# Two attention layers as one stream of 80 pairs, with the first layer's closing in stages

### What is the reference?

```python
def layer0(x, ctx, bbox, w):                     # B, S, D, C = 4, 256, 160, 256; ctx has 1601 rows
    q = heads(x @ w_q)
    k, v = heads(ctx[:, :-8] @ w_k), heads(ctx[:, :-8] @ w_v)
    text = softmax(q @ k.T / sqrt(8)) @ v
    ip = softmax(q @ heads(ctx[:, -8:] @ w_k_ip).T / sqrt(8) + mask(bbox)) @ heads(ctx[:, -8:] @ w_v_ip)
    return merge(text + ip) @ w_out + b_out + x

def layer1(x, ctx, spatial, w):                  # x is layer 0's output
    q = heads(x @ W_q)
    k, v = heads(ctx[:, :-4] @ W_k), heads(ctx[:, :-4] @ W_v)
    probs = softmax(q @ k.T / sqrt(8))
    sem = l2norm(probs @ ctx[:, :-4]) @ l2norm(ctx[:, -4:]).T
    ip_probs = softmax(q @ heads(ctx[:, -4:] @ W_k_ip).T / sqrt(8) + 0.5 * sem) * spatial
    return merge(probs @ v + ip_probs @ heads(ctx[:, -4:] @ W_v_ip)) @ W_out + b_out + x
```

### What does the change do?

Both layers form one stream of 80 steps, fully unrolled, with pairs ordered batch by batch. The score banks rotate over a list of all fills of the stream. Batch b's closing in layer 0 and its queries for layer 1 run as seven stages, one at the end of each of steps 10(b+1)+1 to 10(b+1)+7; each stage is one more fill in the rotation. The cutting of the queries into parts goes to GpSimd, in four steps, and the parts are sent to DRAM some steps later. Layer 1's token products, weights and constants are made and loaded in the prologue. The exponents of layer 1 pass through a ring of three tiles, their two float16 parts share the space of layer 0's exponents, and the values are placed in two halves, left and right of the context, so that consecutive pairs can use the same batch. The second layer's `close` stays as it was.

```diff
+STAGES = ("pT", "o", "oT", "y", "xT", "q", "sc")
+STAGE0 = 1
+CUT_AT = STAGE0 + STAGES.index("q")
+def stage_at(s):
+    j = s % PAIRS - STAGE0
+    b = s // PAIRS - 1
+    return (b, STAGES[j]) if 0 <= b < B and 0 <= j < len(STAGES) else None
+def fills_of(s):
+    ...
+    if stage_at(s):
+        fills.append(("stage",) + stage_at(s))
+    return fills
+FILL_ORDER = [fill for s in range(-2, 2 * G) for fill in fills_of(s)]
+FILL_PLACE = {fill: at for at, fill in enumerate(FILL_ORDER)}
@@ build
-                attend(nc, K, L, layer, KS[layer], QS[layer], VS, ps_x, ps_y, ps_t, ps_v, ps_n)
-                close(nc, K, L, layer, banks, out if layer else None)
+        attend(nc, K, LS, KS, QS, VS, ps_x, ps_y, ps_t, ps_v, ps_n)
+        close(nc, K, LS[1], banks, out)
@@ prepare, the last batch
-                        load_pair(sp, K, L, 0, KS[0], QS[0], 0, 0, first=True)
+                        for s in range(RING):
+                            load_pair(sp, K, KS, QS, s)
@@ attend
-            return (ps_x, ps_y, ps_t)[p % 3]
+        def bank(*fill):
+            return (ps_x, ps_y, ps_t)[FILL_PLACE[fill] % 3]
@@ attend, TensorE
+                def wait_free(*fill):
+                    place = FILL_PLACE[fill] - 3
+                    ...
+                    kind, a, c = FILL_ORDER[place]
+                    if kind == "max":
+                        pe.wait_ge(chunk_max, 8 * a + c + 1)
+                    elif kind == "stage":
+                        pe.wait_ge(stage_out[c], a + 1)
+                    ...
+                def stage(b, name):
+                    wait_free("stage", b, name)
+                    ps = bank("stage", b, name)
+                    if name == "pT":
+                        for u in range(NH):
+                            last = turned_chunks(ps, LS[0]["sc"][:, NH * b + u, :], u)
+                    elif name == "o":
+                        pe.wait_ge(stage_out["pT"], b + 1)
+                        ...
+                    elif name == "q":
+                        pe.wait_ge(stage_out["xT"], b + 1)
+                        ...
+                    last.then_inc(stage_made[name], 1)
-                steps(pe, step)
+                for s in range(-2, 2 * G + 1):
+                    for p in range(FILLS):
+                        ...
+                    if stage_at(s):
+                        stage(*stage_at(s))
@@ attend, ScalarE, layer 1
+                    if layer:
+                        turn = NE * (s - G) + e
+                        at_least(act, low_done, turn - EXPS + 1)
+                        dst = ring[:, turn % EXPS, 0:w]
```

More of the change, by code:

```diff
@@ L98, in build @@
+        vcut = K["late"][:, 0:VCUT].rearrange("p (g c t n) -> p g c t n", g=PAIRS, c=2, t=NT)
+        vaug = K["late"][:, VCUT:LATE].bitcast(F32).rearrange("p (g t i n) -> p g t i n", g=PAIRS, t=NT, i=2)
+        LS = []
         for layer in range(2):
[L99 to L126, removed]
-                attend(nc, K, L, layer, KS[layer], QS[layer], VS, ps_x, ps_y, ps_t, ps_v, ps_n)
-                close(nc, K, L, layer, banks, out if layer else None)
@@ new lines, in build @@
+        with ExitStack() as st:
+            L = LS[0]
+            L.update(parts=(sbuf("qp0", [P, 3, U * P], BF16, st), sbuf("qp1", [D - P, 3, U * P], BF16, st)),
+                     no_max=sbuf("no_max", [MROWS * H, U * P], BF16, st), mask=sbuf("mask", [P, U, 1, IP[0]], F32, st),
+                     vaug=vaug, vcut=vcut,
+                     sent=[st.enter_context(nc.semaphore(f"sent_{m}")) for m in range(2)])
+            e32 = sbuf("e32", [P, NT, C], F32, st)
+            ctx_loaded = st.enter_context(nc.semaphore("ctx_loaded"))
+            queries(nc, K, LS, banks, w, consts, QS, (x, ctx_in, e32, ctx_loaded, bbox, spatial))
+            prepare(nc, K, L, banks, ctx_in, w, e32, ctx_loaded, KS, QS, VS)
@@ L390, in batch @@
                         rows = min(P, TXT[1] - t * P)
-                        for which, dst, src in v_pieces(n, t, rows):
+                        for which, dst, src in v_pieces(n, b, t, rows):
                             last = nc.scalar.activation(dst[0], src, ACT.Copy, scale=scales[0:rows, which:which + 1].bitcast(F32))
@@ L518, in batch @@
                         dve.wait_ge(vh_done, NT * b + t + 1)
[L519 to L523, removed]
+                        for which, dst, src in v_pieces(n, b, t, rows):
+                            last = nc.vector.scalar_tensor_tensor(out=dst[1], in0=src,
+                                                                  scalar=scales[0:rows, which:which + 1].bitcast(F32),
+                                                                  in1=dst[0], op0=ALU.mult, op1=ALU.subtract)
                         last.then_inc(freed[n % 8], 1)
@@ L623, in _ @@
+                sp.wait_ge(padded, 6 * (P // R1 - 1))
+                load(N["wq"][1][0:R1], w["wq"][1][P:D], N["second_in"])
+                sp.wait_ge(blank, 1)
+                for rows in QSS:
+                    load(rows[:, 0:MROWS].rearrange("h r b q -> h r (b q)"), no_max[:], L["sent"][0])
                 for m in range(2):
@@ L629, in _ @@
                         load(dst, parts[m][:, part, :], L["sent"][m])
-                    if layer and m == 0:
-                        load_pair(sp, K, L, layer, KS, QS, 0, 0, first=True)
             @block.tensor
             def _(pe):
-                if first:
-                    pe.wait_ge(first_in, 16 * (3 + B))
-                    for c in range(2):
-                        last = pe.transpose(banks[7][:, c * B * IP[0]:(c + 1) * B * IP[0]], tokens[:, c * P:(c + 1) * P],
-                                            K["ident"][0:B * IP[0], 0:B * IP[0]])
-                    last.then_inc(ip_turned, 1)
+                pe.wait_ge(first_in, 16 * (3 + B))
+                for c in range(2):
+                    last = pe.transpose(banks[7][:, c * B * IP[0]:(c + 1) * B * IP[0]], tokens[:, c * P:(c + 1) * P],
+                                        K["ident"][0:B * IP[0], 0:B * IP[0]])
+                last.then_inc(ip_turned, 1)
                 for u in range(U):
@@ L655, in _ @@
                 pe.wait_ge(loaded, 16 * NLOAD)
-                if layer:
-                    pe.wait_ge(sq_done, 1)
-                    for c in range(2):
-                        last = pe.matmul(banks[0][:, P:P + B * n], ones[:], sq[:, c], start=(c == 0), stop=(c == 1))
-                    last.then_inc(sq_made, 1)
                 for i, (a, b) in enumerate(CH):
@@ L664, in _ @@
                                          start=(c == 0), stop=(c == 1))
+                pe.wait_ge(ip_in, 16 * 6)
+                for i, (a, b) in enumerate(CH):
+                    for c in range(2):
+                        last = pe.matmul(banks[i][0:b - a, B * n:B * (n + n1)], wki1[:, c, a:b], K["ipT"][:, c, :, tok1],
+                                         start=(c == 0), stop=(c == 1))
+                pe.wait_ge(sq_done, 1)
+                for c in range(2):
+                    last = pe.matmul(banks[0][:, B * (n + n1):B * (n + 2 * n1)], ones[:], sq[:, c], start=(c == 0), stop=(c == 1))
                 last.then_inc(kip_made, 1)
-                pe.wait_ge(rep_done, 1)
+                pe.wait_ge(rep_done, 2)
                 pe.wait_ge(q_done, 2)
@@ L672, in _ @@
                                              start=(c == 0), stop=(c == 1))
+                    for c in range(2):
+                        last = pe.matmul(banks[2 + b][0:H * n1, 2 * D:3 * D], ip_rep1[:, c, b, :], wvi1[:, c, :], start=(c == 0), stop=(c == 1))
                     last.then_inc(bv_made, 1)
@@ new lines, in attend @@
+        CH = ((0, P), (P, D))
+        R1 = D - P
+        RC = token_rows(0)
+        whole = sbuf("whole", [P, 2, NT * 2 * S], F32)
+        pe32 = whole[:].rearrange("p n (t q) -> p n t q", t=NT)
+        halves = [whole[:, n].bitcast(F16).rearrange("p (c t q) -> p c t q", c=2, t=NT) for n in range(2)]
+        ph, pl = [halves[n][:, 0] for n in range(2)], [halves[n][:, 1] for n in range(2)]
+        ring = K["late"][:, 0:2 * EXPS * 4 * S].bitcast(F32).rearrange("p (r t q) -> p r t q", r=EXPS, t=2)
@@ L880, in _ @@
-                for s in range(1, RING):
-                    load_pair(sp, K, L, layer, KS, QS, 0, s)
-                load_v(0, 0)
-                sp.wait_ge(L["sent"][1], 16 * 6)
-                if not layer:
-                    sp.wait_ge(L["v_sent"], 16 * 2 * B)
-                    send_cut_v(sp, VSs, L, B - 1)
-                with sp.Fori(1, G // 4, 1) as k:
-                    for o in range(4):
-                        load_v(k, o - 3)
-                        load(k, o)
-                for s in range(G - 3, G):
-                    load_v(0, s)
@@ L893, in _, with load_v @@
-                if not layer:
-                    sp.wait_ge(L["v1_sent"], 16 * B)
+                    if layer_of(s) and s % PAIRS == 0:
```

(220 more changed lines are left out.)

803 lines of the change are left out of this document (398 added, 405 removed).

### What did one profiled run look like?

The page is one execution under the profiler, slowest core; times in us unless marked ns, Lnnn a source line. Parts: engine busy times, 40 slices in busy tenths (PEclk is TensorE's granted clock), DMA queues, the critical chain, the costliest instruction groups (busy, mean ns, idle before and its releaser), DMA issues. The chain is left out here.

```text
span 1598.4 us, 37267 instructions
## 1 busy us (share of the span) xinstructions
PE 1458.5 (91%) x12870; PEld 908.1 (57%) x12870; DVE 1150.7 (72%) x1679; ACT 1064.9 (67%) x1892; POOL 179.0 (11%) x328
## 2 busy tenths in 40 slices
PE   6799779999999998499999999999999999999995
PEld 4455423333333335177677776767677777777774
DVE  4888778888888854777677776777677776777625
ACT  2465458888888872467677776767676776767752
POOL 4643300000000002000000000000000000000000
PEclk9899969999999999599999999999999999999996
DMA  5267741122111201201101011001110011101000
GB/s 150 89 184 205 190 121 49 48 54 53 49 48 48 54 15 52 72 23 29 29 24 26 23 28 30 24 22 27 29 28 24 20 28 30 28 19 29 6 1 17
DMA packets 79631, 80.93 MB, mean 51 GB/s; under 512 B 28248, under 2 KB 66764, under 8 KB 79516
## 3 DMA queue, kind: packets, MB, share of 16 engines
q1 hardware_dynamic: 79516, 79.20, 18.5%
HBM read 50.39 MB, written 28.75 MB: 50 GB/s over the span
## 5 line engine op out<-in xcount | busy, mean ns | idle before, releaser
L1160 DVE TENSOR_TENSOR pl<-pe,ph 128x1024 f16<-128x1024 f32 (+1 forms) x280 | 319.4, 1141 | 96.4 <-ACT ph L1092 94.1
L1089 ACT ACTIVATE pe<-ps_x 128x1024 f32<-128x1024 f32 x240 | 245.9, 1025 | 130.4 <-PE ps_x L979 125.9
L1145 DVE TENSOR_REDUCE mx<-ps_y 128x2 f32<-128x800 f32 (+2 forms) x240 | 235.9, 983 | 121.5 <-PE ps_y L931 119.7
L1015 PE MATMUL ps_v<-eh,ph 128*128 128x269 f16 x1040 | 292.9, 282 | 0.0
L1015 PE MATMUL ps_n<-eh,ph 128*128 128x269 f16 x1040 | 290.6, 279 | 0.0
L1092 ACT CAST ph<-pe 128x1024 f16<-128x1024 f32 (+1 forms) x280 | 275.6, 984 | 8.9
L1018 PE MATMUL ps_v<-eh,pl 128*128 128x269 f16 x960 | 268.6, 280 | 4.3 <-issue 4.3
L1017 PE MATMUL ps_v<-el,ph 128*128 128x269 f16 x960 | 269.7, 281 | 0.0
L1017 PE MATMUL ps_n<-el,ph 128*128 128x269 f16 x960 | 268.0, 279 | 0.0
L1018 PE MATMUL ps_n<-eh,pl 128*128 128x269 f16 x960 | 267.0, 278 | 0.0
L1145 DVE TENSOR_REDUCE mx<-ps_t 128x2 f32<-128x800 f32 (+2 forms) x240 | 235.5, 981 | 17.5 <-PE ps_t L931 15.4
(11 more groups left out here) (314 smaller groups left out, 1887.5 us busy)
## 6 DMA issues: line engine op xcount, KB each, us to landing
v_cols<-vcut SPq DMA_DIRECT2D x4, 1690.0 KB, 13.9
vb<-v_cols SPq DMA_DIRECT2D x40, 169.0 KB, 2.3
e<-in_ctx SPq DMA_DIRECT2D x4, 1536.0 KB
kb<-k_parts SPq DMA_DIRECT2D x80, 74.9 KB
kb<-k_parts SPq DMA_DIRECT2D x80, 74.7 KB
k_parts<-kp SPq DMA_DIRECT2D x12, 400.0 KB
vb<-v_cols SPq DMA_DIRECT2D x40, 117.0 KB, 2.0
qb<-q_parts SPq DMA_DIRECT2D x160, 25.0 KB
```

Source lines behind the costliest of these rows:

```text
L1015: pe.matmul(ps, hi, eh, start=(t == 0), stop=False)
L1089: nc.scalar.activation(dst, src, ACT.Exp, scale=SCALE).then_inc(exp_done, 1)
L1145: nc.vector.tensor_reduce(mx[:, (o + d) % 2, c, :], scores_bank(p)[:, :, 0:w], AX.X, ALU.max).then_inc(chunk_max, 1)
L1160: nc.vector.tensor_tensor(pl[:, o % 2, t0:t1, :], pe32[:, 0, t0:t1, :], ph[:, o % 2, t0:t1, :], ALU.subtract).then_inc(low_done, 1)
```

### How fast was the old version?

| | before |
|---|---|
| median of 3 runs | 1606.24 us |
| profiled execution, its own time | 1601.3 us |
| span of its trace | 1598.4 us |
| busy share of the span: PE, PEld, DVE, ACT, POOL | 91%, 57%, 72%, 67%, 11% |
| mean granted TensorE clock | 0.959 |

### What did the forecast say?

TensorE was taken as the bound once layer 1's units begin, starved at the seam before. 68 us gained there less 37 for moved work saves 31, the prologue's cost offset: about 1575 us, range 1553 to 1597.

### Did it help?

Change in run time: -3.5%.

The changed kernel takes 1551.02 us (median, 1549.73 to 1554.54) against 1606.14 us before: a ratio of 0.9653 (95% interval 0.9626 to 0.968), 55 us less. The prediction's range, 1553 to 1597, begins 2 us above that. The profiled execution took 1552.15 us, its span 1550.2 us; that is 49 and 48 us less than before's.

The account below looks back on a forecast made before the run.

Parts of the forecast that it names:

- The gap between the layers: Between layer 0's last running maxima and layer 1's first units: filling it makes units begin near 610, 68 us earlier.
- a full step of layer 0: Pair 39's full step, inside the filled gap: taken at 9.6 us, from 25 steps in 240 us.
- The work that moved: Closing and queries moved into full steps: 1.3 us for each of 21 layer 0 stages, 27 us, plus batch 3's 10.
- batch 3 in layer 1: Batch 3's closing and queries in TensorE-bound steps: 8 us paid in full, 10 with waits.
- the forecast's strongest way to a slower kernel: In-order bank turn stalls TensorE near 3.5 us a stage: 21 stages cost 74, kernel 1622 us; chance of slower 0.10.
- The step that failed: Unrolled loops, earlier loads of four pairs and a kept clock: give back about the prologue's perhaps 2 us.
- the longer prologue: Before layer 0: layer 1's preparations lengthen it by perhaps 2 us.
- The mean over 400 us that the prediction read: In layer 1, after its first units: TensorE is the bound, 391.24 busy of 400 us.

### Why was the prediction wrong in size?

The kernel became 55 us faster where 31 were forecast, and the measured 1551 us lies 2 us below the range of 1553 to 1597. The gap between the layers gave what was forecast; a loop's cost, which the forecast did not have, gave most of the rest.

**The main cause was read rightly.** The time came from the gap between the layers. Before, 97.9 us passed from layer 0's last running maxima to layer 1's first unit (the products that fill its steps): draining, closing, queries, their way through DRAM, and a ramp of 16.8 us at a granted clock of 0.50. With both layers as one stream it is 31.0 us, a gain of 66.9 us where 68 were forecast (in which a full step of layer 0 stood at 9.6 us; it takes 9.50). It moved the end one for one, because TensorE is full from there on (400.00 busy of 400 us) and the last 85.8 us are unchanged. That the gap gives this is read from the two traces, whose stretches add up to the spans; no run opened it again alone.

**The work that moved was sized well.** Layer 0's closing and layer 1's queries now run as seven stages a batch, each a fill of one of three score banks. The forecast was 1.3 us for each of the 21 stages in layer 0, 27 in all, and 10 us for batch 3 in layer 1. Measured over plain steps, those of a pair of heads without a stage, they cost 30.0 and 9.5 us. With every stage's matmuls run twice the kernel took 1584.3 us, 33 more: 8.4 to 9.6 us a batch. So the price is TensorE's work and not the wait for a bank's turn, which was the forecast's strongest way to a slower kernel and is under 2 us a batch.

**The step that failed was the loop.** The prediction put unrolling, earlier loads and a kept clock together at about 2 us, as much as the longer prologue. In the kernel before, steps ran in a loop of four, and in layer 1 this cost 21.6 us: one step in four, eight in all, took 24 to 25 us instead of 21.7, with TensorE idle up to 2.0 us at the head of the body, waiting for nothing but its own issue. With TensorE's steps alone written out in the kernel before, all steps of layer 1 took 21.7 us, that layer shortened by 21.8 us, and one execution took 1579.4 us. The mean over 400 us that the prediction read, 391.24 busy, held this: 2% of idle time that no stage of the change had to fill. Layer 1 thus became 9.9 us shorter although it took in batch 3's stages: 21.6 off, 9.5 on, and 2 on from steps of 21.76 instead of 21.70 us and from its start.

The Trainium skill, Runtime: NRT & Kernel Launch, section Instruction fetch mechanics, says that a taken branch whose target is outside the instructions at hand makes the engine fetch them before it goes on. The traces agree: with an idle time of 1.89 us at the head of layer 1's body, and with the packets that bring TensorE's instructions, 75 in 760 us of layer 1's loop, 55 in the same stretch when TensorE's steps are written out, and none in 280 us of layer 0's loop, where no step is long. That the idle time is the wait for such a packet is argued, not shown.

**A gain that was not seen.** The change places layer 0's products one fill earlier, where TensorE waited 0.55 us for VectorE in each step. With that place put back alone the kernel took 1552.6 us in one execution, and plain steps 9.66 us instead of 9.29. Unrolling had made them slower: in the kernel before they took 9.50 us in the loop and 9.66 written out on all engines. Net, layer 0's plain steps are 0.21 us shorter, 8 us over the layer; the forecast kept them as they were.

**The prologue** grew by 6.5 us in the profiled execution, not 2. In the three traces with the old prologue layer 0's first maxima come at 208.0 to 210.3 us, in the three with the new one at 214.8 to 216.8. When the last batch's context is loaded, 3.2 us are lost already (149.75 us against 146.55). Then the queue of loads and stores sends four pairs' keys and queries, 14.6 us of issue, ahead of the last batch's stores, which start at 186.8 us instead of 177.5. That order was not tried alone, so the cause stays open.

The sum from the traces: 66.9 and 9.9 gained, 22.0 and 6.5 paid, 48.3 us of the span, which fell by 48.2. That is 17 more than the 31 forecast: 21.6 from the loop and 8 from the plain steps, less 6.5 for the prologue, 3 for the stages, 2 for layer 1's steps and 1 at the gap.

The profiled execution of before was 4.8 us below its median. What makes executions of one kernel differ so, 1600.3 to 1611.1 us for the kernel before, was not tried. On record they go with the mean granted clock, though not strictly: 0.958 and 0.957 in the two shortest, 0.950 in the longest, but 0.956 in one of 1610.4 us. No trace shows where a longer execution loses its time, so the last 6 to 7 us stay open.

### What carries over to other kernels?

Where two phases are joined only through a small tensor, look first at how long the engine that bounds the next phase stands idle between them: here filling that gap paid in full, and the work moved into full steps cost its own time on the bounding engine, so both terms could be read from the trace. Then list single steps, not a mean over hundreds of microseconds: a loop's return showed here as one long step in every body of layer 1, and its whole cost came back when the body was written out. Write out the bounding engine alone first: that was enough here. A phase without long steps has nothing to gain by it; layer 0's steps became slower, 9.50 to 9.59 us.

### What did the runs show of the hardware?

- The return of the loop cost TensorE 2.2 to 3.7 us in layer 1, where four steps hold some 1,585 records of matmuls and weight loads (3549 and 3548 in 400 us, which are 17.9 steps), and the queue that brings TensorE's instructions moved 75 packets in 760 us. In layer 0, with some 820 records (324 and 324 in 30 us), it showed nowhere: every step took 9.50 us, and that queue moved nothing in 280 us. The 3.7 us hold a short stretch at the lower clock (0.83 granted from 1325 to 1335 us).
- Writing the steps out made layer 0's steps slower, 9.50 to 9.59 us with TensorE alone and 9.66 with all engines. In the last case TensorE has a second wait for VectorE's maxima, 0.2 us a step; what makes either slower was not found.
- Between the layers the same products of the closing, with nearly full TensorE, took 7.5 us in the trace of the kernel before and 13.2 us in that of the kernel with all engines written out, which then ran at a granted clock of 0.51 for 20 us; the gap between the layers took 7.6 us more. Nearly the same work thus ran at either level; what decided it was not found.
